# A twelve-layer fused kernel: opening order, score masking and maxima of the first cross-attention, low halves of the wide blocks, and the place of the state-space products

### Which function is being tuned?

```
L0 cross: context 8 x 1664 x 96, latents = layernorm(x); keys of context and latents are l2-normed;
          masked softmax over the 1664 context keys and the 64 latents, two heads of 64
L1/L2 cross: softmax(x Wq (context Wk)^T / 8) (context Wv), 16 heads of 64, 64 queries x 1664 keys per core
L3 cross: scores of 4 heads, only the 32 largest of 1664 kept (top_k), softmax, mean over heads;
          then a state-space (s4d) convolution whose kernel K = 2 Re(sum_n dC_n exp(dtA_n l)) hangs on weights alone
```

### Which lines change?

- **Opening.** The zeroing of `latT` is gone; ScalarE copies the latents into the second half of LAT instead (`l0_lat2`). The SyncE queue loads rows of batch 1 only once those of batch 0 have landed, rows of batch 2 later still, and the mask row of batch 0 itself. VectorE takes the statistics of batches 1 and 2 at other places, those of batch 3 in the loop; GpSimd makes the low half of its own context after the first fold.
- **Loop.** The matmul with `padrow` is gone. The maxima are kept in bf16 and turned and spread by bf16 matmuls. The floor of the key sums is the second element of a pair whose maximum a reduction takes. In TensorE's order `max_T` stands behind the first group of keys and `max_bcast` ahead of the last. Context rows are loaded ahead of the weight packs.
- **Wide blocks.** VectorE makes the low half of group 1 behind the maxima of group 2.
- **State-space kernel.** Of the 8 products, 1 (was 5) is made in the experts' layer, 2 before the low halves of the second wide cross-attention, 5 (was 3) in the search; its copy into a bank follows both search tiles. ScalarE makes the selectors of tile 0.

```diff
@@ layer_l0_cross, sp
         load_rows(e, 0)
+        e.wait_ge(setup["x_in"].sem, setup["x_in"](16))
         load_T(e, 0)
+        e.wait_ge(rows_in[0].sem, 16)
+        load_rows(e, 1)
         e.dma_start(g.w["l0x"][:, first:], g.a["l0x"][:, first:]).then_inc(f["l0_w_late"].sem, 16)
-        load_rows(e, 1)
+        e.wait_ge(f["l0_mask"].sem, f["l0_mask"](1))
+        load_mask(e, 0)
+        e.wait_ge(std_in[0].sem, 16)
         load_rows(e, 2)
-        e.wait_ge(std_in[0].sem, 16)
         load_T(e, 1)
...
+            if b >= 2 and b + RB - 2 < B:
+
+                e.wait_ge(f["o_mm"].sem, f["o_mm"](b - 1))
+                load_rows(e, b + RB - 2)
             if 1 <= b <= 3:
                 name = ("l0a", "l0f", "l1x")[b - 1]
                 e.dma_start(g.w[name], g.a[name]).then_inc(g.w_in[name].sem, 16)
@@ pool
-        p.memset(latT, 0.0).then_inc(f["l0_lat_zero"].sem, 1)
-        e.wait_ge(f["l0_lat_zero"].sem, f["l0_lat_zero"](1))
...
         own_context()
         key_fold(0)
+        own_low()
         scaled(0)
@@ dve
-            ln(v.tensor_reduce(ksum, ksq[b % 2].rearrange("p c (h d) -> p c h d", h=2)[:, :, :, 0:32], AX.X, ALU.add))
-            v.tensor_tensor(ksum, ksum, floor[b % 3][:, :, None].to_broadcast([KP, NCH + 1, 2]), ALU.max).then_inc(f["k_sum"].sem, 1)
+            ln(v.tensor_reduce(sf[b % 3][:, :, :, 0], ksq[b % 2].rearrange("p c (h d) -> p c h d", h=2)[:, :, :, 0:32], AX.X, ALU.add))
+            v.tensor_reduce(ksum, sf[b % 3], AX.X, ALU.max).then_inc(f["k_sum"].sem, 1)
...
-        variances(1)
+        row_stats(e, 1)
...
-        row_stats(e, 2)
+        row_variances(e, 1)
...
-        row_variances(e, 2)
...
-        row_stats(e, 3)
+        row_stats(e, 2)
         key_sums(0)
-        row_variances(e, 3)
+        row_variances(e, 2)
...
                 scores(b, j)
+            if b == 0:
+                variances(3)
             key_max(b)
@@ pe
-        fill_early(2)
+        fill_early(1)
         first_norm["pe"](e)
...
-                    t.matmul(o, latT[:, b, :], wlat[:, b, :], start=True, stop=False)
-                    m = t.matmul(o, padrow, g.ones[0:1, :], start=False, stop=True)
+                    m = t.matmul(o, latT[:, b, :], wlat[:, b, :], start=True, stop=True)
...
-            t.transpose(misc[:, 0:KP], mxp, g.ident[0:KP, 0:KP]).then_inc(f["s_maxT"].sem, 1)
+            t.matmul(misc[:, 0:KP], mxp, g.ident_bf[0:KP, 0:KP], start=True, stop=True).then_inc(f["s_maxT"].sem, 1)
...
-            t.matmul(misc[0:KP, P:2 * P], mq.to_broadcast([P, KP]), g.ident, start=True, stop=True).then_inc(f["s_mb"].sem, 1)
+            t.matmul(misc[0:KP, P:2 * P], mq.to_broadcast([P, KP]), g.ident_bf, start=True, stop=True).then_inc(f["s_mb"].sem, 1)
...
             if b == 0:
-                deviations_T(3)
+                fill_early(1)
             if b == B - 1:
                 values(1)
-            max_T(b)
+
+            def first_maxima():
+                if b == 0:
+                    deviations_T(3)
+                max_T(b)
+
             if b + 2 < B:
-                keys(b + 2)
-            if b == B - 2:
-                values(0)
-            max_bcast(b)
+                keys(b + 2, {1: first_maxima, 3: lambda: max_bcast(b)})
+            else:
+                max_T(b)
+                if b == B - 2:
+                    values(0)
+                max_bcast(b)
             if b >= 1:
                 weighted(b - 1)
+            else:
+                fill_early(2)
@@ cross_attention
         start_layer(g, e, layer)
+        if layer == 6:
+            e.wait_ge(ln1["ready"].sem, ln1["ready"](1))
+            g.s4["pool_products"](e, range(1, 3))
...
-            if by_dve(k):
+            if by_dve(k) and k > 1:
                 low_half(v, e, k)
+            if k == 2:
+                low_half(v, e, 1)
@@ layer_l1_moe, layer_l3_cross
-        g.s4["pool_products"](e, range(0, 5))
+        g.s4["pool_products"](e, range(0, 1))
...
-                e.wait_ge(f["k_copied"].sem, f["k_copied"](len(SPANS) * NTL))
-                e.wait_ge(g.s4["done"].sem, g.s4["done"](1))
-                s.activation(KERNEL, g.s4k, ACT.Copy).then_inc(f["k_kernel"].sem, 1)
+                e.wait_ge(f["k_inv"].sem, f["k_inv"](1))
+                ln(s.activation(sel[0], g.fold, ACT.Copy, scale=zi[0]))
+                s.activation(unsel[0], sel[0], ACT.Copy, scale=-1.0).then_inc(f["k_sel_act"].sem, 1)
+        e.wait_ge(g.s4["done"].sem, g.s4["done"](1))
+        s.activation(KERNEL, g.s4k, ACT.Copy).then_inc(f["k_kernel"].sem, 1)
...
                 if k == 1 and r == 0:
-                    finish(0)
+                    inverse_sum(0).then_inc(f["k_inv"].sem, 1)
...
-        g.s4["pool_products"](e, range(5, 8))
+        g.s4["pool_products"](e, range(3, 8))
```

More of the change, by code:

```diff
@@ L230, in pool_late @@
         ln(p.memset(g.cT_hi[96:97, :], 1.0))
-        ln(p.tensor_copy(g.ident_bf, g.ident))
         ln(p.tensor_copy(g.tmask, g.t8))
@@ L348, in layer_l0_cross @@
     stats, mv = late.take(6 * NCH)[0:KP], late.take(2 * NCH)[0:KP]
-    floor = [late.take(NCH + 1)[0:KP] for _ in range(3)]
+    sf = [late.take(4 * (NCH + 1)).rearrange("p (c h two) -> p c h two", h=2, two=2)[0:KP] for _ in range(3)]
     lnfloor = late.take(1)
@@ L355, in layer_l0_cross @@
     kinv = [late.take(2 * (NCH + 1)).rearrange("p (c h) -> p c h", h=2)[0:KP] for _ in range(2)]
-    mxp, mq = late.take(P)[0:KP], late.take(1)
+    mxp, mq = late.take(2 * P, BF16)[0:KP, 0:P], late.take(4, BF16)[:, 0:1]
+    late.take(1)
     mrow = late.take(P)[0:KP]
@@ L359, in layer_l0_cross @@
     zsel, zlat = late.take(S), late.take(CW)
-    padrow = late.take(KP)[0:1]
     maskf = tmp.take(KEYS)[0:B]
@@ L369, in layer_l0_cross @@
     first_norm = layernorm(g, g.x, lat, nt=NT, out_T=latT[:, :, 0:S], gain=g.col("l0x_gl"), shift=g.col("l0x_bl"), bank=4, again=True, between=lambda e: (row_stats(e, 0), row_variances(e, 0)))
-    f = flags(g, l0_own=1, l0_zero=1, l0_pool_w=1, l0_w_late=16, l0_lat_zero=1, l0_mask=1, l0_bo=1,
+    f = flags(g, l0_own=1, l0_zero=1, l0_pool_w=1, l0_w_late=16, l0_mask=1, l0_bo=1,
               c_var=B, c_std=B, c_stdT=B, c_stdT_sb=B, c_scaled=B, k_mm=NKS * B, k_sq=NKS * B, k_fold=B, k_sum=B, k_inv=B,
@@ L373, in layer_l0_cross @@
     f = steps(g, f, rows_T="l0_wT l0_latT", products="q_mm q_ss l0_F l0_F_lat l0_o0 l0_o1 l0_o2 l0_y1 l0_y2", dve_step="q_max q_ready l0_F_dve l0_norm0 l0_norm1 l0_norm2",
-              act_step="l0_wmean l0_wcentred l0_w_act q_sq l0_latr q_inv l0_F_act")
+              act_step="l0_wmean l0_wcentred l0_w_act q_sq l0_latr l0_lat2 q_inv l0_F_act")
     f.update(flags(g, x_done=1))
@@ L448, in sp @@
                 e.dma_start(g.w[name], g.a[name]).then_inc(g.w_in[name].sem, 16)
-            if b >= 2 and b + RB - 2 < B:
-                e.wait_ge(f["o_mm"].sem, f["o_mm"](b - 1))
-                load_rows(e, b + RB - 2)
     def pool(e):
         ln, p = g.link["pool"], nc.gpsimd
-        p.memset(latT, 0.0).then_inc(f["l0_lat_zero"].sem, 1)
-        e.wait_ge(f["l0_lat_zero"].sem, f["l0_lat_zero"](1))
-        ln = g.link["pool"]
         ln(p.memset(avT, 0.0))
@@ L464, in pool @@
         ln(p.memset(wall[DC:DC + 2, :, :], 1.0))
-        ln(p.memset(padrow, MASKED))
         for i in range(3):
-            ln(p.memset(floor[i][:, LAT:LAT + 1], 64.0e-16))
+            ln(p.memset(sf[i][:, LAT, :, 1], 64.0e-16))
         ln(p.memset(lnfloor, LN_FLOOR))
-        p.memset(padrow[:, 0:S], 0.0).then_inc(f["l0_zero"].sem, 1)
+        p.tensor_copy(g.ident_bf, g.ident).then_inc(f["l0_zero"].sem, 1)
         e.wait_ge(f["l0_zero"].sem, f["l0_zero"](1))
@@ L515, in own_context, with own_low @@
             ln(p.tensor_copy(g.cT_hi[0:DC, :], ctxT[0][0:DC, :]))
+        def own_low():
             p.tensor_tensor(g.cT_lo, ctxT[0][0:DC, :], g.cT_hi[0:DC, :], ALU.subtract).then_inc(f["l0_own"].sem, 1)
@@ L608, in dve @@
                 g.ffn_prep["dve_scales"](e)
-                g.s4["dve_den"](e)
         e.wait_ge(f["s_mrow"].sem, f["s_mrow"](B))
@@ L663, in deviations @@
             ln(a.activation(lnv, mv.rearrange("p (c two) -> p c two", two=2)[:, :, 1], ACT.Ln, bias=g.eps5[0:KP, :]))
-            a.activation(floor[b % 3][:, 0:NCH], lnv, ACT.Exp, bias=lnfloor[0:KP, :])
+            a.activation(sf[b % 3][:, 0:NCH, :, 1], lnv[:, :, None].to_broadcast([KP, NCH, 2]), ACT.Exp, bias=lnfloor[0:KP, :])
             a.activation(std, lnv, ACT.Exp, scale=0.5)
@@ L709, in act @@
         deviations_T(0)
-        e.wait_ge(f["l0_mask"].sem, f["l0_mask"](1))
-        load_mask(e, 0)
         e.wait_ge(f["q_mm"].sem, f["q_mm"](1))
@@ L715, in act @@
         a.activation(latr[0:S, :, :], g.ps[0:S, 4:6, :].rearrange("p a (b d) -> p (a b) d", d=D), ACT.Copy).then_inc(f["l0_latr"].sem, 1)
-        deviations(1)
+        a.activation(latT[:, :, S:], latT[:, :, 0:S], ACT.Copy).then_inc(f["l0_lat2"].sem, 1)
         e.wait_ge(f["q_max"].sem, f["q_max"](1))
@@ L719, in act @@
```

(44 more changed lines are left out.)

### Where does the old version spend its time?

How to read it: one execution, slowest core, us unless ns; L and a number is a source line. 1 busy time by engine, 2 the same in 40 slices (tenths; PEclk the granted TensorE clock), 3 DMA queues, 4 the chain that set the end, 5 groups by cost and what they waited for, 6 DMA issues and landing times.

```text
span 444.0 us, 7721 instructions; the slowest of 8 cores (439.7 to 444.0 us)
## 1 busy us (share of the span) xinstructions
PE 391.5 (88%) x2910; PEld 276.3 (62%) x2930; DVE 292.2 (66%) x733; ACT 192.9 (43%) x397; POOL 222.5 (50%) x248
## 2 busy tenths in 40 slices
PE   2898999999889897999999998989998836898887
PEld 1577999898745543578886464678874313674444
DVE  2988998889868865565634524756346499936463
ACT  3544454442438744275561443465643341114531
POOL 6955978778590030044446999954332169302000
PEclk9999999999999996999999999999999977999999
DMA  6747866000000000989300000000004000460000
GB/s 154 221 119 226 247 190 224 3 3 1 0 1 0 0 2 0 326 289 321 142 1 3 0 1 1 0 1 1 1 0 156 0 0 1 139 241 0 1 2 3
DMA packets 5798, 33.59 MB, mean 76 GB/s; under 512 B 1233, under 2 KB 2050, under 8 KB 4994
## 3 DMA queue, kind: packets, MB, share of 16 engines
q1 hardware_dynamic: 4992, 32.97, 23.2%
q10 hardware_dynamic: 770, 0.13, 0.2%
HBM read 32.96 MB, written 0.03 MB: 74 GB/s over the span
## 4 chain that ended last, share of the span: by engine, by line
PE 52%; DVE 28%; ACT 8%; DMA 4%; issue 4%; POOL 1%; SPq 1%; ACTq 0%; DVEq 0%; POOLq 0%
PE banks L245 6%; DMA room<-in_ctx_rows 4%; DVE room L2613 3%; PE banks L800 3%; PE banks L865 3%; DVE room L2608 3%; PE banks L1611 3%; PE banks L1627 2%; PE banks L1631 2%; PE banks L1628 2%; PE banks L839 2%; PE banks L1612 2%; PE banks L1613 2%; PE banks L1590 2%; PE banks L1902 2%
## 5 line engine op out<-in xcount | busy, mean ns | idle before, releaser
L245 PE MATMUL banks<-ctx_hi 128*128 128x512 bf16 x390 | 101.7, 392 | 13.0 <-DVE room L2613 11.0
L1429 POOL TENSOR_TENSOR room<-room 128x768 bf16<-128x768 f32 (+1 forms) x24 | 40.6, 1693 | 65.9 <-ACT room L1468 39.9
L245 PEld LDWEIGHTS banks<-ctx_hi 128*128 128x128 bf16 x410 | 39.8, 104 | 51.2 <-issue 15.6
L1491 DVE TENSOR_REDUCE room<-banks 128x1 f32<-128x512 f32 x64 | 34.8, 584 | 20.7 <-PE banks L1590 20.1
L1467 ACT ACTIVATE room<-banks 128x768 bf16<-128x768 f32 (+1 forms) x32 | 27.7, 865 | 29.4 <-PE banks L1613 25.8
L506 POOL TENSOR_TENSOR room<-room 128x1792 f32<-128x1792 f32 x7 | 23.5, 3358 | 14.5 <-ACT room L696 14.5
L1611 PE MATMUL banks<-room,ctxT_hi 97*128 97x256 bf16 x104 | 28.5, 274 | 0.0
L1612 PE MATMUL banks<-room,ctxT_hi 96*128 96x256 bf16 x104 | 28.4, 273 | 0.0
L1613 PE MATMUL banks<-room,ctxT_lo 96*128 96x256 bf16 x104 | 28.1, 270 | 0.0
L1468 ACT ACTIVATE room<-banks 128x768 f32<-128x768 f32 (+1 forms) x32 | 27.5, 860 | 0.0
L589 DVE TENSOR_REDUCE room<-room 128x128 f32<-128x1792 f32 x8 | 26.6, 3328 | 0.3
(11 more groups left out here) (583 smaller groups left out, 904.7 us busy)
## 6 DMA issues: line engine op xcount, KB each, us to landing
room<-in_moe SPq DMA_DIRECT2D x1, 6144.0 KB, 31.5
room<-in_ctx_rows SPq DMA_DIRECT2D x9, 637.0 KB, 6.8
room<-in_ctx_T SPq DMA_DIRECT2D x8, 624.0 KB, 6.5
room<-in_moe SPq DMA_DIRECT2D x1, 4100.0 KB, 15.8
room<-in_l1s SPq DMA_DIRECT2D x1, 2048.0 KB, 9.8
room<-in_l1x SPq DMA_DIRECT2D x1, 1920.0 KB, 12.2
room<-in_l2x SPq DMA_DIRECT2D x1, 1920.0 KB, 35.5
room<-in_moe_b SPq DMA_DIRECT2D x1, 1024.0 KB, 6.8
```

The source lines that it names most:

```text
L245: g.nc.tensor.matmul(g.ps[:, bank, :], rows[:, 0:P], rows[:, 0:BANK], start=True, stop=True)
L1429: eng.tensor_tensor(pl[k % 3][:, 0:n, :], pf[k % 2][:, 0:n, :], ph[k % 3][:, 0:n, :], ALU.subtract).then_inc(sem, 1)
L1491: v.tensor_reduce(pm[:, u // 4, u % 4:u % 4 + 1], unit_bank(b, u)[:, 0:n], AX.X, ALU.max).then_inc(f["x_red"].sem, 1)
```

### How long did it take before?

| | |
|---|---|
| median of 3 runs | 445.43 us |
| profiled execution, its own time | 446.02 us |
| span of its slowest core | 444.0 us (cores 439.7 to 444.0) |
| TensorE busy | 391.5 us (88%), 2910 matmuls |
| VectorE busy | 292.2 us (66%) |
| ScalarE / GpSimd busy | 192.9 us (43%) / 222.5 us (50%) |
| chain that ended last | PE 52%, DVE 28%, ACT 8%, DMA 4%, issue 4% |

### What was expected?

TensorE was taken to bound the first cross-attention, VectorE close behind and pacing early batches. Loop 5, opening 2, wide cross-attentions 2.9 and search 0.8 summed to 10.7 us, giving 434.7 us, between 430 and 441.

### What happened to the run time?

Run time went down by 1.2%.

| | before | after |
|---|---|---|
| median | 445.43 us | 439.77 us (438.80 to 441.21, 4 runs) |
| ratio | | 0.9881, 95% interval 0.9843 to 0.9919 |
| span of the slowest core | 444.0 us | 438.4 us (cores 433.1 to 438.4) |
| TensorE busy, matmuls | 391.5 us, 2910 | 389.7 us, 2892 |
| VectorE busy | 292.2 us | 286.1 us |

A forecast was written before the change was run, and what follows sets the result against it.

The forecast's parts named there:

- masking matmul: First cross-attention: each batch loses this matmul, 0.48 us of TensorE, of which 0.4 us was counted.
- The second wide cross-attention: Low half of 2.55 us leaves the chain and GpSimd reaches its own low halves sooner; 2 us gained.
- the search: Search: the two selectors leave VectorE's chain, a gain of 0.8 us.
- The longer GpSimd work in the search: Search: GpSimd's longer work still ends near the search's end and costs nothing.
- The first wide cross-attention: Low half of 0.94 us leaves the chain, moving behind the maxima the next block awaits; 0.9 us gained.
- The opening: Kernel start: loads in order of need and no zeroing bring latents and key norms some 2 us sooner.
- The loop: First cross-attention: less TensorE work, a cheaper floor and no wait for rows give about 5 us over eight batches.
- The wait for context rows: First cross-attention: the 1.55 us wait should go, as the rows are issued ahead of a weight pack.
- The rival named in the prediction: Held-back loads land late: opening loses 3 us, loop keeps 1.5 of 5; 443 us, within 2% (chance of within 2%: 0.34).
- the floor of the key sums: First cross-attention: 1.12 us beside a GpSimd operation becomes about 0.2 us as a reduction; early batches gain.

### Why the prediction missed half of the gain

- **Main cause of the gain.** TensorE's work per batch bounds the first cross-attention in sum. Its masking matmul was priced at 0.4 us for each of eight batches, 3.2 us; with it put back alone the kernel took 442.69 us instead of 439.77, so it is 2.9 of the 5.7 us gained. Right, and the largest single part. On TensorE itself the scores of the seventh and the eighth batch begin 10.75 us apart with it and 10.14 without it (core 7), so the engine was given 0.6 us a batch there, and the whole cross-attention less than eight times that.
- **The second wide cross-attention, predicted 2 us, gave 1.75; the search, predicted 0.8, gave 1.0.** On the slowest core the second wide block went from 63.10 to 61.35 us. The low half that took VectorE 2.55 us beside GpSimd took 0.96 us in its new place, and GpSimd began its first one at 282.98 us, having waited 1.92 us for ScalarE, where before it was still busy with state-space products when ScalarE had finished. The longer GpSimd work in the search cost nothing, as forecast. These two were not tried alone; their gains are read from the traces of both kernels.
- **The first wide cross-attention, predicted 0.9 us, gave 0.2.** The 0.94 us left VectorE's chain, but behind it VectorE now waits 0.50 us for the next score units of TensorE. The block's maxima come 0.3 us sooner, and the rest is TensorE's own work. The mis-sized step is to count an operation on the chain at its full length without looking at what its engine would await next.
- **The opening, predicted 2 us faster, was 1.0 us slower than the old one. This is the step that failed, and 3.0 of the 5.1 us by which the result missed the 434.7 us forecast.** It was argued that rows loaded in order of need, and latents that are not zeroed, bring the latents and the key norms 2 us sooner. They came no sooner: on the slowest core the statistics of the rows of batch 1 began at 15.56 us instead of 15.85, and in the mean of the cores TensorE began the product of the queries at 14.15 instead of 14.04 us and the first scores at 25.8 instead of 25.1. Holding back the rows of batch 2 (issued at 17.4 us instead of by 7 us) went with a program of VectorE that takes one batch of statistics, 3.1 us, between the first scores and the first reduction of key maxima, where it had stood in a slack ahead of the scores. That reduction began at 35.4 us in the mean instead of 32.3, and the rows of batches 4 and 5, next in the queue, were issued at 38.05 us instead of 32.71 on the slowest core. With loads, statistics and filler as before the kernel took 438.72 us. Most of the 3.1 us is made good in the next batch, as the same work is then not done there; what remains is that the cores become unequal: with the old opening they lie 2.8 to 4.2 us apart instead of 5.3 to 8.4, at the same mean span (435.0 and 434.8 us). Which of the parts of the opening costs the 1.0 us stays open: one alone gave 439.79 (filler) and 439.75 us (load order), both within the uncertainty, and load order and statistics together 438.63.
- **The loop, predicted 5 us with the wait for rows, gave about 4.** With the old opening, which leaves that term out, the first cross-attention ended 3.9 us sooner than before in the mean of the cores (120.8 instead of 124.7 us). While VectorE takes statistics, its 10.2 us from one key maxima to the next bound the batch, and the interval from the third to the fourth maxima was 10.1 us before the change already.
- **The wait for context rows, predicted to go, stayed.** For the rows of batch 7 it was 1.55 us before and 1.73 us after on the slowest core. It was read as a matter of the weight pack ahead in the queue; but the load was issued when the weighted sums of an earlier batch freed its buffer (at 69.01 us), and the change moved a pack of 1.9 MB from 59.86 to 69.38 us, beside it. A second wait, 1.35 us for the rows of batch 4, came with the late issue in the opening. In the kernel after, cores 0, 3, 5 and 7 waited for no rows in the loop and finished the layer at 119.0 to 121.2 us; the other four waited 3.1 to 3.7 us each and finished at 123.0 to 124.6. Loads are not the whole difference: core 3 lost 1.7 us in a wait for GpSimd.
- **Main cause of the shortfall.** The new opening, and the weight packs loaded among the context rows, made the cores unequal, and the time is that of the slowest. With the old opening, and the weight packs loaded only from the fifth batch on, no core waited for a load in the loop, the cores lay 1.6 to 2.1 us apart instead of 5.3 to 8.4, and the kernel took 436.90 us (ratio 0.9776, 0.9741 to 0.9812). That is 2.9 of the 5.1 us missed; the packs alone gave 1.2. The other 2.2 us are gains that the forecast counted and no variant showed, above all the 2 us in the opening. That the loads slow each other on the memory is argued from this, not shown by itself; the kernel before with its packs moved was not run.
- **The rival named in the prediction** (loads held back land too late, 443 us) had the right mechanism, in part, and too large a size: the time was 439.8.
- **TensorE's clock** in the opening reached its upper level late on three of eight cores when one filler fewer ran there (1.92 instead of 1.03 us for the query product). With the filler back alone all eight took 1.03 us again and the time is 439.79 us: it was real, and VectorE's later work covered it.
- **Not tried alone:** the floor of the key sums as a reduction, bf16 maxima, and the removal of the zeroing. The prediction read the floor from one row of 1.12 us; it took that long in four of eight batches on the slowest core, and the change saves VectorE 4.0 us in all there (5.7 to 1.7). The interval from the sixth to the seventh key maxima fell from 12.7 to 10.9 us on five of the cores, of which the masking matmul explains 0.6 and the order of the maxima nothing; the floor (0.9 us) and the four small VectorE operations that moved out of that batch (1.2 us) are the likely rest, not all of it counting, as the parts exceed the whole.

### What carries over to other kernels?

Price a saving on an engine that another one paces by the sum over the whole loop: the work it has fallen behind with is hidden while the other is slower, and paid where that one has less to do. On several cores, read the landmarks of every core: here the old opening left the mean span of the cores where it was and still gained 1.0 us, since the time is that of the slowest. And before counting on an earlier issue of a load, look at what released its issue: a buffer that comes free is not moved by the order of the queue.

### What did the runs show of the hardware?

- The same program on eight cores ended the same layer at 119.0 to 124.6 us; the four cores that waited for loads of 0.6 MB in its loop (3.1 to 3.7 us each) ended at 123.0 to 124.6, the others at 119.0 to 121.2. With 3.85 MB of other loads taken out of this stretch and the old opening it was 119.7 to 120.7 us.
- A VectorE tensor_tensor of 28 elements took 0.19 us alone and 1.12 us beside a GpSimd operation; a reduction of 56 elements took 0.21 us beside one (at 63.47 us on core 4, under a GpSimd scaling from 61.64 to 63.92 us).
- With one filler matmul of 1.9 us fewer ahead of it, the next 3 to 6 us of TensorE took up to twice their time on three cores of eight; the granted clock of 12 to 20 us read 1.00 on two of them and 0.79 on the third. The filler does not make it certain: with the whole old opening in place, one core of eight still took 1.89 us for the query product.
